# Stacked score products, one gate-bias product a batch, and expert weights cast by DMA in a gated cross-attention block with a mixture of experts

**Trace summary.** One profiled execution on the slowest core, in us unless ns is written; L12 is line 12 of the kernel. 1 busy time (PEld: TensorE's weight loads), 2 busy tenths in 40 slices (PEclk: granted clock), 3 DMA queues, 4 the chain that ended last, 5 costly groups with the idle time before them and its releaser, 6 DMA issues.

```text
span 233.7 us, 4257 instructions
## 1 busy us (share of the span) xinstructions
PE 216.4 (93%) x1160; PEld 117.4 (50%) x1160; DVE 180.3 (77%) x466; ACT 155.0 (66%) x311; POOL 158.2 (68%) x211
## 2 busy tenths in 40 slices
PE   6759889999999989799999899999999999999983
PEld 2514566867787655344544344444444444444431
DVE  4567988977897756799885989976889876768771
ACT  2348476886786669576779676676666766776661
POOL 1678997998776417888653877666685665555561
PEclk9999999999998899999999999999999999999998
DMA  5896000000000257752055567045467063466301
GB/s 176 288 420 247 4 0 1 1 3 0 0 4 0 68 137 169 179 146 39 11 164 126 126 127 181 1 141 134 126 151 205 31 169 93 105 180 158 112 3 45
DMA packets 12361, 24.94 MB, mean 107 GB/s; under 512 B 1234, under 2 KB 2228, under 8 KB 12340
## 3 DMA queue, kind: packets, MB, share of 16 engines
q1 hardware_dynamic: 12340, 24.69, 38.1%
HBM read 23.38 MB, written 1.31 MB: 106 GB/s over the span
## 4 chain that ended last, share of the span: by engine, by line
PE 54%; POOL 11%; issue 5%; ACT 2%; DVE 1%; POOLq 0%; DVEq 0%
PE bank L486 15%; PE bank L487 15%; PE bank L488 15%; POOL side_lo L1626 7%; PE bank L596 2%; POOL w_lo L1517 2%; PE bank L556 1%; PE bank L609 1%; PE bank L627 1%; PE bank L728 1%; ACT prob_t L864 1%; PE bank L617 0%; PE bank L581 0%; PE bank L580 0%; POOL rstd L1482 0%
## 5 line engine op out<-in xcount | busy, mean ns | idle before, releaser
L1626 POOL TENSOR_TENSOR side_lo<-prob_t,side_hi 128x512 f16<-128x512 f32 x67 | 77.6, 1159 | 42.0 <-ACT side_hi L993 40.4
L1361 DVE SCALAR_TENSOR_TENSOR bank<-bank,fb,score 128x512 f32<-128x512 f32 x63 | 47.6, 755 | 13.7 <-PE bank L488 12.4
L993 ACT ACTIVATE side_hi<-prob_t 128x512 f16<-128x512 f32 x67 | 42.0, 628 | 24.0 <-DVE prob_t L1370 23.8
L985 ACT ACTIVATE score<-bank,fb 128x512 f32<-128x512 f32 x68 | 46.3, 681 | 14.6 <-PE bank L488 13.7
L486 PE MATMUL bank<-xt_hi,w_hi 128*128 128x512 f16 x136 | 51.6, 379 | 0.0
L487 PE MATMUL bank<-xt_lo,w_hi 128*128 128x512 f16 x136 | 51.5, 379 | 0.0
L488 PE MATMUL bank<-xt_hi,w_lo 128*128 128x512 f16 x136 | 51.5, 379 | 0.0
L1370 DVE TENSOR_TENSOR prob_t<-bank,cw_all 128x512 f32<-128x512 f32 x63 | 43.6, 692 | 6.5
L486 PE MATMUL bank<-side_hi,w_hi 128*128 128x512 f16 (+1 forms) x69 | 26.0, 377 | 3.7 <-POOL side_lo L1626 3.5
L488 PE MATMUL bank<-side_hi,w_lo 128*128 128x512 f16 (+1 forms) x69 | 25.9, 376 | 0.0
L487 PE MATMUL bank<-side_lo,w_hi 128*128 128x512 f16 (+1 forms) x69 | 25.9, 376 | 0.0
(11 more groups left out here) (165 smaller groups left out, 365.8 us busy)
## 6 DMA issues: line engine op xcount, KB each, us to landing
cw_all<-cw_scratch SPq DMA_DIRECT2D x24, 512.0 KB, 6.2
cw_all<-cw_scratch SPq DMA_DIRECT2D x8, 384.0 KB, 5.1
w_raw<-w_in SPq DMA_DIRECT2D x3, 960.0 KB, 10.0
x<-x_in SPq DMA_DIRECT2D x4, 256.0 KB, 8.2
cw_all<-cw_scratch SPq DMA_DIRECT2D x8, 128.0 KB, 2.8
fside<-fside_in SPq DMA_DIRECT2D x1, 768.0 KB, 9.3
y_out<-x SPq DMA_DIRECT2D x3, 256.0 KB, 6.5
att<-att_in SPq DMA_DIRECT2D x1, 512.0 KB, 5.0
```

The source lines that it names most:

```text
L985: nc.scalar.activation(silu[:, par, :], bank[2 * par][:, :], ACT.Silu, bias=cols(fb, FB_B1 + j, 1)).then_inc(silu_ready, 1)
L993: nc.scalar.activation(h_hi[:, (b + r) % HBUFS, :], h_v[:, (b + r) % 2, :], ACT.Copy).then_inc(h_hi_ready, 1)
L1361: nc.vector.scalar_tensor_tensor(h_u[:, :], h_u[:, :], cols(fb, FB_B3 + j, 1), silu[:, par, :], ALU.add, ALU.mult).then_inc(u_ready, 1)
L1626: nc.gpsimd.tensor_tensor(h_lo[:, at, :], h_v[:, (b + r) % 2, :], h_hi[:, at, :], ALU.subtract)\
```

**Old kernel.**

- median of 3 runs: 234.9 us (233.45 to 235.46)
- profiled execution: 235.44 us, span 233.7 us
- TensorE (PE) busy: 216.4 us, 93%
- VectorE (DVE) busy: 180.3 us, 77%
- ScalarE (ACT) busy: 155.0 us, 66%
- GpSimd (POOL) busy: 158.2 us, 68%

**Computes.**

```python
def attn(Q, K, V, mask, attn_bias, ...):             # 4 batches, 512 queries, 32 keys, 16 heads of 8
    q, k, v = heads(Q @ Wq.T + bq), heads(K @ Wk.T + bk), heads(V @ Wv.T + bv)
    scores = einsum('bhqd,bhkd->bhqk', q, k) / sqrt(8)
    scores = where(mask == 0, -1e9, scores) + attn_bias   # one bias per head, query and key, for all batches
    return merge(softmax(scores) @ v) @ Wo.T + bo

def ffn(x):                                          # 2048 tokens, 32 experts of 64, top 4 in 4 of 8 groups
    weights, indices = gate(x @ gw + gb)
    y = sum over experts e: cw[:, e] * ((silu(x @ w1e + b1e) * (x @ w3e + b3e)) @ w2e + b2e)
    return y + shared(x)

x = x + tanh(g_xattn) * attn(layernorm(x), ctx, ctx, mask, fside, ...)
x = x + tanh(g_ffn) * ffn(layernorm(x))
```

**Patch.** Batches 1 to 3 put high queries, low queries and high queries on 96 partitions (three parts of 32 rows, four heads at a time) against a matching stack of keys, so one product of 128 columns does for four heads what three products did; a tile has four of them. SyncE's DMA queue moves the rows into the stacks (12 small DMAs for the keys once, 12 for the queries of each batch), and GpSimd multiplies the stacked keys by the head mask, once a batch. Batch 0 keeps its three 512-column products. The bias of the gate becomes one product a batch for the first two batches. GpSimd issues three DMAs that load the expert weights a second time and cast them to float16; ScalarE's copies go. Eight idle products are added in one early step.

```diff
+            def stack_keys():
+                sp.wait_ge(k_stack_cleared, 1)
+                sp.wait_ge(k_step, 3)
+                for s, part in enumerate((k_hi, k_hi, k_lo)):
+                    for g in range(CHUNKS):
+                        sp.dma_start(k_stack[s * CROWS:(s + 1) * CROWS, g, :],
+                                     part[g * CROWS:(g + 1) * CROWS, KEYS:BATCHES * KEYS]).then_inc(k_stacked, 16)
+            def stack_queries(b):
+                sp.wait_ge(q_hi_ready, b + 1)
+                if b == 3:
+                    sp.wait_ge(score_psum, 2 * TPB)
+                for s in (0, 2, 1):
+                    if s == 1:
+                        sp.wait_ge(q_lo_ready, b + 1)
+                    part = q_lo if s == 1 else q_hi
+                    for g in range(CHUNKS):
+                        sp.dma_start(q_stack[s * CROWS:(s + 1) * CROWS, b % 2, g, :],
+                                     part[g * CROWS:(g + 1) * CROWS, b % 2, :]).then_inc(q_stacked[b], 16)
...
+                if soon(n):
+                    nc.tensor.matmul(product_bank(n)[:, 0:TE].rearrange("p (t e) -> p t e", t=TPB), bo_pick[:, :],
+                                     bo_rows[:, DIM:DIM + EXPERTS].unsqueeze(1).to_broadcast([2 * KEYS, TPB, EXPERTS]),
+                                     start=True, stop=True)
                 for t in range(TPB):
...
-                    if soon(n):
-                        nc.tensor.matmul(out, bo_pick[:, :], bo_rows[:, DIM:DIM + EXPERTS], start=True, stop=False)
...
+                elif t.place == 0:
+                    pe.wait_ge(q_stacked[t.batch], 16 * 3 * CHUNKS)
+                    pe.wait_ge(kbd_stacked, t.batch)
...
+                for g in range(CHUNKS):
+                    mm = nc.tensor.matmul(cols(bank[t.par], g), cols(q_stack[:, t.batch % 2, g, :], t.place),
+                                          kbd_stack[0:STACK, t.batch - 1, g, :], start=False, stop=True,
+                                          skip_group_check=True)
+                mm.then_inc(score_psum, 1)
...
                 if (c, r) == (FIRST_C, 1):
+                    keep_warm(8, bank[2])
                     norm_transpose(1)
...
-            def weights_hi(c, r):
...
-                nc.scalar.activation(unit_weights(w_hi, j), unit_weights(w_raw, j), ACT.Copy).then_inc(w_hi_ready, 1)
...
+                if (c, r) == (FIRST_C, 3):
+                    query_scale(1)
                 exps(Tile(c, r, 0))
...
-                if (c, r) == (FIRST_C, 3):
-                    query_scale(1)
...
-            KEYS_AT = {(FIRST_C, 3): 1, (0, 3): 2, (1, 3): 3}
...
-                if isinstance(c, int) and (c, r) in KEYS_AT:
-                    keys_apart(KEYS_AT[c, r])
...
+            nc.gpsimd.memset(k_stack[:, :, :], 0.0).then_inc(k_stack_cleared, 1)
...
+            def keys_stack_apart(b):
+                if b == 1:
+                    pool.wait_ge(k_stacked, 16 * 3 * CHUNKS)
+                    pool.wait_ge(own_ready, 1)
+                keys = k_stack[:, :, (b - 1) * KEYS:b * KEYS]
+                nc.gpsimd.tensor_tensor(
+                    kbd_stack[:, b - 1, :, :].rearrange("p g (h k) -> p g h k", h=HPC),
+                    keys.unsqueeze(2).to_broadcast([P, CHUNKS, HPC, KEYS]),
+                    own_head[:, :].unsqueeze(1).unsqueeze(3).to_broadcast([P, CHUNKS, HPC, KEYS]), ALU.mult)\
+                    .then_inc(kbd_stacked, 1)
...
-                pool.wait_ge(w_hi_ready, j + 1)
+                if j == 0:
+                    pool.wait_ge(first_w_loaded, 48)
+                    pool.wait_ge(w_hi_loaded, 48)
+                if j == FIRST_UNITS:
+                    pool.wait_ge(w_loaded, 48)
...
-            QUERY_LO_AT = {(0, 0): 1, (0, 3): 2, (1, 2): 3}
+            QUERY_LO_AT = {(-1, 3): 1, (0, 3): 2, (1, 2): 3}
...
-            KEYS_AT = {(-1, 1): 1, (0, 1): 2, (1, 1): 3}
+            CAST_AT = FIRST_C, 1
+            def load_w_hi():
+                for k, w_d in enumerate((w1_d, w3_d, w2_d)):
+                    pool.dma_start(w_hi[:, k * FW:(k + 1) * FW], w_d).then_inc(w_hi_loaded, 16)
+            KEYS_AT = {(0, 0): 1, (0, 2): 2, (1, 1): 3}
...
+                if (c, r) == CAST_AT:
+                    load_w_hi()
...
-                    keys_lo_apart(KEYS_AT[c, r])
+                    keys_stack_apart(KEYS_AT[c, r])
```

More of the change, by code:

```diff
@@ L63 @@
 B2_ROWS = CW_W + 2
+CROWS = HPC * HD
+STACK = 3 * CROWS
 CHUNK = 4
@@ L103, in program @@
         k_hi, k_lo = sb("k_hi", [P, BATCHES * KEYS], F16), sb("k_lo", [P, BATCHES * KEYS], F16)
-        kbd_hi = sb("kbd_hi", [P, BATCHES * HK], F16)
-        kbd_lo = sb("kbd_lo", [P, BATCHES * HK], F16)
+        kbd_hi = sb("kbd_hi", [P, HK], F16)
+        kbd_lo = sb("kbd_lo", [P, HK], F16)
+        k_stack = sb("k_stack", [P, CHUNKS, (BATCHES - 1) * KEYS], F16)
+        kbd_stack = sb("kbd_stack", [P, BATCHES - 1, CHUNKS, P], F16)
+        q_stack = sb("q_stack", [STACK, 2, CHUNKS, SEQ], F16)
+        own_head = sb("own_head", [P, HPC], F32)
         v_rep = sb("v_rep", [P, BATCHES * DIM], F32)
@@ L122, in program @@
         qf = sb("qf", [P, 2, SEQ], F32)
-        q_hi, q_lo = sb("q_hi", [P, TOKENS], F16), sb("q_lo", [P, TOKENS], F16)
+        q_hi, q_lo = sb("q_hi", [P, 2, SEQ], F16), sb("q_lo", [P, 2, SEQ], F16)
         score = sb("score", [P, TPB, HK], F32)
@@ L185, in program @@
             sem("pick_cleared"), sem("bo_pick_ready"), sem("bo_hi_ready"), sem("bo_ready"))
-        w_hi_ready, w_split = sem("w_hi_ready"), sem("w_split")
+        w_hi_loaded, w_split = sem("w_hi_loaded"), sem("w_split")
         eps_ready, neg_mean_ready = sem("eps_ready"), sem("neg_mean_ready")
@@ L196, in program @@
             sem("xn_ready"), sem("xt_psum"), sem("xt_hi_ready"), sem("xt_lo_ready"))
+        k_stack_cleared, k_stacked, own_ready, kbd_stacked = (
+            sem("k_stack_cleared"), sem("k_stacked"), sem("own_ready"), sem("kbd_stacked"))
+        q_stacked = [sem(f"q_stacked{b}") for b in range(BATCHES)]
         q_psum, qf_ready, q_hi_ready, q_lo_ready = (
@@ L440, in _ @@
                 .then_inc(b2_loaded, 16)
+            def stack_keys():
[16 more added lines that the diff above has]
+                                     part[g * CROWS:(g + 1) * CROWS, b % 2, :]).then_inc(q_stacked[b], 16)
+            stack_keys()
+            for b in range(1, BATCHES):
+                stack_queries(b)
             def store_cw(b):
@@ L533, in logits @@
                     th, tl = cols(xt_hi, b * TPB + t), cols(xt_lo, b * TPB + t)
-                    if soon(n):
-                        nc.tensor.matmul(out, bo_pick[:, :], bo_rows[:, DIM:DIM + EXPERTS], start=True, stop=False)
-                    nc.tensor.matmul(out, th, gw_hi[:, :], start=not soon(n), stop=False)
-                    nc.tensor.matmul(out, th, gw_lo[:, :], start=False, stop=False)
-                    mm = nc.tensor.matmul(out, tl, gw_hi[:, :], start=False, stop=True)
+                    nc.tensor.matmul(out, th, gw_hi[:, :], start=not soon(n), stop=False, skip_group_check=soon(n))
+                    nc.tensor.matmul(out, th, gw_lo[:, :], start=False, stop=False, skip_group_check=soon(n))
+                    mm = nc.tensor.matmul(out, tl, gw_hi[:, :], start=False, stop=True, skip_group_check=soon(n))
                 mm.then_inc(logit_psum, 1)
@@ L569, in scores @@
                     return
[L570 to L574, removed]
+                if t.n == 0:
+                    pe.wait_ge(q_hi_ready, 1)
+                    pe.wait_ge(q_lo_ready, 1)
+                    pe.wait_ge(kbd_hi_ready, 1)
+                    pe.wait_ge(kbd_lo_ready, 1)
+                elif t.place == 0:
+                    pe.wait_ge(q_stacked[t.batch], 16 * 3 * CHUNKS)
+                    pe.wait_ge(kbd_stacked, t.batch)
                 if t.after(2):
@@ L580, in scores @@
                 nc.tensor.matmul(bank[t.par][:, :], ident16[:, :], cols(side_hi, t.place, HK), start=True, stop=False)
-                nc.tensor.matmul(bank[t.par][:, :], ident16[:, :], cols(side_lo, t.place, HK), start=False, stop=False)
-                split_product(bank[t.par][:, :], cols(q_hi, t.n), cols(q_lo, t.n), cols(kbd_hi, t.batch, HK),
-                              cols(kbd_lo, t.batch, HK), start=False).then_inc(score_psum, 1)
+                nc.tensor.matmul(bank[t.par][:, :], ident16[:, :], cols(side_lo, t.place, HK), start=False, stop=t.batch > 0)
+                if t.batch == 0:
+                    split_product(bank[t.par][:, :], cols(q_hi[:, 0, :], t.n), cols(q_lo[:, 0, :], t.n), kbd_hi[:, :],
+                                  kbd_lo[:, :], start=False).then_inc(score_psum, 1)
+                    return
+                for g in range(CHUNKS):
[3 more added lines that the diff above has]
+                mm.then_inc(score_psum, 1)
             def weighted_values(t):
@@ L826, in query_scale @@
                 act.wait_ge(qf_ready, n + 1)
```

(25 more changed lines are left out.)

**Estimate beforehand.** The prediction took TensorE to set the pace in the tile loop, GpSimd and VectorE close behind. From 234.9 us it took 3 for TensorE's relief and 0.5 for weight copies, added 0.5 for batch 1's start: about 231.9, range 228.5 to 236.

**Outcome.** The kernel now needs 4.0% more time.

The changed kernel takes 245.15 us (median of 4 runs, 242.74 to 246.79) against 235.18 us: a ratio of 1.0405 (95% interval 1.0305 to 1.0505), slower by about 10 us. The profiled execution has a span of 243.6 us.

A forecast was written before the change was run, and what follows sets the result against it.

The forecast's parts named there:

- TensorE sets the pace, and the stacked scores relieve it: Tile loop: TensorE is busy throughout; four 128-column products replace three, gaining 0.25 to 0.35 us a tile, 3.0 to 4.2 in all.
- a price for products on other partitions: Stacked scores: a product on other partitions costs more before the next starts, so four take 0.3 to 0.4 us, not 0.22.
- Two gate batches: Gate bias: three bias products less in each of two batches, six times 0.1 to 0.2, about 0.9 us gained.
- 3 of 4 to 5 us: Tile loop: TensorE is relieved of 4 to 5 us, but 3 us counted because GpSimd and VectorE are close behind.
- The 0.5 us forecast for ScalarE's weight copies: Where the last units open the expert stage, dropping ScalarE's weight copies may give 0.5 us.
- The start of batch 1, "0.5 us lost": Between low queries and scores: stacking DMAs and GpSimd's three issues, partly recovered by earlier low queries and VectorE's freedom; 0.5 us lost.
- The earlier low queries: Start of batch 1: starting the low queries earlier recovers part of the delay from stacking DMAs, within the 0.5 us lost.
- The strongest way to the other side, a late casting load: Casting load lands several us late, holding GpSimd and batch 1's scores: 5 us lost, about 237 us; no separate chance given.

**Why the prediction was wrong.**

**The main cause.** The kernel is 10 us slower because each query stack is moved by 12 small DMAs that SyncE issues one after the other, about 0.62 us each (one of batch 1 took 1.54). From the high queries of batch 1 (26.8 us) to the last issue (35.4) pass 8.6 us, and TensorE waits 4.28 us for the stack; for batch 2 it waits 2.40 us. After each wait its granted clock is at 0.5 for some 10 us. With 3 DMAs a batch instead of 12 (the queries of three of the four groups of heads left out) the kernel took 231.9 us instead of 245.2. With all of them, but idle products in the waits, the clock stayed at full and it took 239.2 us. So of these 13 us the low clock costs 5 to 6 and the waiting itself 7.3. With the old scores and the rest of the change the kernel took 237.0 us, 5 more than with 3 DMAs a stack and 3 more than the kernel before, which took 234.1 beside it. That 13 - 5 + 3 = 11 meets the 10 measured follows from the same times and is no separate proof.

**TensorE sets the pace, and the stacked scores relieve it: right, with a relief that was undersized.** 0.25 to 0.35 us a tile were forecast; a tile's scores went from 1.08 to 0.66 us, 0.42 less. I had feared a price for products on other partitions; the four take 0.23 us at full clock, 0.057 each. The Trainium skill, "TensorE: Matmul & The Clock Gate", section "Wait — 56ns, not 53.3ns?", gives 55.6 ns from start to start at 128 columns at full clock and 106.7 at the low one; the trace agrees, with 0.057 and, after the waits, 0.43 / 4 = 0.107. Two gate batches gave 0.6 us each, 1.2 for 0.9 forecast.

What reached the time is less. From tile 8 to the experts the kernel took 44.96 us before, 40.85 with idle products in the waits, and 42.18 with the old scores and the rest of the change. So in eight tiles the stacks gave 1.3 us, of 8 x 0.42 = 3.4 us of TensorE's time; that not all of the relief would reach the time was forecast, but 3 of 4 to 5 us is a larger share than this. The other 2.8 us came without the stacks. Up to 1.2 of them are the gate batches, and before, the granted clock had fallen near 76 us, where with the idle products it did not. The rows of 75 to 80 us, before and with the idle products; the first pair of columns is TensorE's busy time, and the third figure from the end is the granted clock:

```profile
75.00:80.00 5.00, 5.00 (x28) 3.54 (x27) 3.02 (x11) 3.04 (x7) 2.39 (x5) 0.71 0.06 14
...
75.00:80.00 5.00, 3.92 (x39) 3.01 (x38) 4.86 (x24) 1.99 (x5) 4.19 (x5) 1.00 0.00 0
```

The kernel with 3 DMAs a stack is 5.1 us faster than the one with the old scores and the rest of the change (231.9 and 237.0). That is 12 times 0.42, but by luck: with the old scores the granted clock was 0.79 from 35 to 40 us, and that is in the 5.1. The 0.5 us forecast for ScalarE's weight copies no run shows by itself.

**The start of batch 1, "0.5 us lost": the step that failed.** The scores of batch 1 began 5.2 us later (36.72 for 31.57). I saw that the stacking lay between the low queries and the scores, but gave the DMAs no price. It was to be had from SyncE's loads in the kernel before, one behind the other (the start and the length of the issue, in us):

```profile
2.10 0.43 SPq L425 DMA_DIRECT2D mask_i<-mask_in  x1
...
3.52 0.57 SPq L428 DMA_DIRECT2D rows<-rows_in  x1
```

At 0.43 to 0.57 us each, 12 of them are over 5 us for a stretch in which there was no slack (low queries ready at 31.47, scores at 31.57). The earlier low queries did come (28.4 for 31.5 us), and were of no use, since they were issued behind the eight of the high ones. I also counted batch 1 alone; batch 2 waited 2.40 us.

**The clock was no term of the sum at all.** A wait of 4.28 us was followed by a granted clock of 0.50 to about 47 us, one of 2.40 by the same to about 67. The page of before had shown such a stretch, PEclk at 8 tenths near 76 us. The two waits are not all that lowers the clock: in the profiled execution with 3 DMAs a stack, TensorE waited 0.5 us for the first one and 0.9 for ScalarE just ahead of it, and the clock was still at 0.50 from 35 to 40 us. The Trainium skill, "TensorE: Matmul & The Clock Gate", section "What's actually happening", says that the low clock is the default and that recent activity of TensorE releases it; the run with idle products in the waits agrees, with a granted clock of 1.00 from 35 to 65 us and 5.9 us less.

**The strongest way to the other side, a late casting load: the wrong DMA.** It was feared to hold up the scores and the low weights. It landed in 7.9 us (the median of the profile page), and with it undone the kernel still took 243.8 us and TensorE still waited 7.5 us for the stacks. What it does cost is GpSimd's time: 1.87 us to issue three DMAs, which delays the low half of a bias; TensorE waits 1.25 us, and with the load undone that wait is gone. I had named that burden, but gave it no price of its own within the 0.5 us. With the scores as before, the rest of the change costs 3 us (237.0 us against 234.1). GpSimd's late statistics are the likely reason by the trace: they ended at 29.2 us before, and at 32.1 with the old scores put back, behind 1.88 us of issuing and 1.64 us of low queries. With the stacks and no casting load they ended at 28.9. What each of the two costs in time was not tried with the old scores.

**Issuing elsewhere does not help by itself.** With four of the twelve issued by ScalarE the stacks landed sooner (scores of batch 1 at 34.4 us instead of 36.7), and the kernel took 243.9 us: ScalarE's copies waited behind its own issuing, and TensorE waited for those. The Trainium skill, "DMA: Bandwidth & Descriptors", section "Rules for kernel authors", says that spreading DMAs over engines adds no bandwidth and only saves issue time of a sequencer; the trace agrees on the saving (SyncE was done with batch 1 at 32.1 us, not 35.4), and shows who paid it. Fewer and larger DMAs with all the data, the change that the cause calls for, were not tried.

**What to carry to other kernels.**

Count the DMAs between a producer and its consumer, not only their bytes: each one costs the issuing engine its issue, in a row, and the last piece of data stands behind all of them. A wait that is put in front of the engine that sets the pace costs more than its length where its clock falls after it, so price the stretch behind the wait too. When work is moved to an engine that is already full, look for what stands behind it in that engine's order; here both the casting load on GpSimd and the issues on ScalarE were paid there.

**What the runs showed of the hardware.**

An issue took SyncE about 0.62 us for rows of 1 KB (8 of the queries in 4.94 us) and 0.63 for rows of 192 bytes (8 of the keys in 5.04 us): between these two the size did not matter. Single issues were longer, up to 1.54 us in batch 1; why was not looked into. On ScalarE it took 0.68 to 0.69 (four in 2.77 and 2.72), on GpSimd, with a cast, 0.62 (three in 1.87). One product of VectorE, the masked values of 128x384, took 0.53 us before, 1.01 after and 2.02 in the two runs with the old scores put back, while GpSimd worked beside it; why was not looked into.
